# Retention: a batch's normalisation, gate and output projection done inside the tiles of the next batch

## The edit

Batch b's scaling, gating, transposes, output projection and addition for tile t are issued inside tile t of batch b+1. The first and the last batch stand outside the loop, and the last batch keeps its second phase at the end. The state product goes into the gate's bank G, and the gate of tile t is now projected within tile t, after the scores; the output projection uses the bank of v. The next batch's first two tiles are normalised, and its first tile is projected to q, k and v, in the last tile of the batch before. In the diff the removed lines, which stand in the kernel above, are left out.

```diff
@@ -1163,61 +1163,93 @@
...
+                dve.sem_inc(x_done, 1)
+                def fresh_tile(g, t):
+                    if not isinstance(g, int) or g > 1:
+                        dve.wait_ge(xnT_psum, g - 1)
                     dve.tensor_scalar(xn[:, t % 2, :], k.x[:, g, :], k.mean[:, bass.ds(g, 1)], fresh[:, bass.ds(g, 1)],
                                       ALU.subtract, ALU.mult).then_inc(xn_ready, 1)
...
+                def turn(n, t, link):
...
+                    dve.wait_ge(qk_psum, n + 1)
+                    link(dve.tensor_tensor(turned[:, :], ps[:, QK, :], turn_c[:, t, :], ALU.mult))
+                    for i in range(2):
+                        link(dve.tensor_tensor(half(part[:, :], i), half(ps[:, QK, :], 1 - i), half(turn_s[:, t, :], i), ALU.mult))
+                    dve.tensor_tensor(qk[:, t % 2, :], turned[:, :], part[:, :], ALU.add).then_inc(turned_ready, 1)
+                def squares(n, t, link):
+                    dve.wait_ge(o_ready, n + 1)
+                    link(dve.tensor_tensor(sq[:, :], o[:, t, :], o[:, t, :], ALU.mult))
+                    link(dve.tensor_reduce(ss[:, t, :], sq[:, :].rearrange("p (h d) -> p h d", h=RH), AX.X, ALU.add))
+                def roots(b, link):
+                    squares(b * TB + TB - 1, TB - 1, link)
+                    dve.tensor_scalar(ss[:, :, :], ss[:, :, :], 1.0 / DV, 1e-5, ALU.mult, ALU.add).then_inc(var_ready, 1)
+                    dve.wait_ge(root_ready, b + 1)
+                    link(dve.reciprocal(rs[:, :, :], root[:, :, :]))
+                def gated(t, link):
+                    o3 = o[:, t, :].rearrange("p (h d) -> p h d", h=RH)
+                    link(dve.tensor_tensor(o3, o3, rs[:, t, :].unsqueeze(2).to_broadcast([P, RH, DV]), ALU.mult))
+                    dve.tensor_tensor(o[:, t, :], o[:, t, :], sg[:, t, :], ALU.mult).then_inc(y_ready, 1)
+                def residual(g, t, link):
+                    link(dve.tensor_scalar(xres[:, t % 2, :], k.x[:, g, :], keep[:, bass.ds(g, 1)], offset[:, bass.ds(g, 1)], ALU.mult, ALU.add))
+                def add(g, t, bank):
+                    dve.wait_ge(out_psum, g + 1)
+                    dve.tensor_tensor(k.x[:, g, :], xres[:, t % 2, :], ps[:, bank, 0:D], ALU.add).then_inc(x_done, 1)
+                def batch(b, before, after):
                     dve.sem_clear(step)
                     link = chain(dve, step)
...
                     for t in range(TB):
...
+                        n, g = b * TB + t, (b - 1) * TB + t
+                        if before:
+                            if t == 0:
+                                roots(b - 1, link)
+                            gated(t, link)
+                        dve.wait_ge(s_psum, n + 1)
                         for r in range(2):
                             dve.tensor_tensor(attn[:, r, :, :], ps[:, S0 + r, 0:KC * P].rearrange("p (c i) -> p c i", c=KC),
                                               causal[:, :].unsqueeze(1).to_broadcast([P, KC, P]), ALU.mult).then_inc(attn_ready, 1)
+                        if t + 1 < TB or after:
+                            turn(n + 1, (t + 1) % TB, link)
+                        if t + 2 < TB or after:
+                            fresh_tile(n + 2, t)
+                        if t > 0:
+                            squares(n - 1, t - 1, link)
+                        if before:
+                            residual(g, t, link)
                         if t + 1 < TB:
...
+                            dve.wait_ge(new_psum, b * (TB - 1) + t + 1)
+                            if t > 0:
+                                link(dve.tensor_tensor(state[:, :], state[:, :], ps[:, G, 0:RV], ALU.add))
+                            dve.tensor_tensor(state[:, :], state[:, :] if t else ps[:, G, 0:RV], decay[:, :], ALU.mult).then_inc(state_ready, 1)
+                        if before:
+                            add(g, t, V)
+                fresh_tile(0, 0)
+                fresh_tile(1, 1)
+                turn(0, 0, link)
+                batch(0, False, True)
+                with hinted(dve, 1, B - 1) as b:
+                    batch(b, True, True)
+                batch(B - 1, True, False)
+                dve.sem_clear(step)
+                link = chain(dve, step)
+                roots(B - 1, link)
+                for t in range(TB + 1):
+                    if t < TB:
+                        gated(t, link)
+                    if t > 0:
+                        g = (B - 1) * TB + t - 1
+                        residual(g, t, link)
+                        add(g, t, S0 + t % 2)
+                dve.wait_ge(x_done, NT + 1)
             @block.scalar
             def _(act):
@@ -1225,44 +1257,59 @@
                 act.activation(keep[:, :], fresh[:, :], ACT.Sqrt).then_inc(fresh_root, 1)
...
+                def roots(b):
                     act.wait_ge(var_ready, b + 1)
                     act.activation(root[:, :, :], ss[:, :, :], ACT.Sqrt).then_inc(root_ready, 1)
+                def turned_out(g, t):
+                    act.wait_ge(yT_psum, g + 1)
+                    act.activation(yT[:, t % 2, :, :], ps[:, TURN, :].rearrange("p (c q) -> p c q", c=RH), ACT.Copy).then_inc(yT_ready, 1)
+                def batch(b, before, after):
                     for t in range(TB):
...
+                        n, g = b * TB + t, (b - 1) * TB + t
+                        act.wait_ge(qkT_psum, n + 1)
+                        act.activation(qkT[:, :, :], ps[:, QKT, :].rearrange("p (c q) -> p c q", c=4), ACT.Copy).then_inc(qkT_ready, 1)
+                        if before and t == 0:
+                            roots(b - 1)
+                        if t + 1 < TB or after:
+                            values(n + 1, t + 1)
+                        if before:
+                            act.wait_ge(y_ready, g + 1)
+                        act.wait_ge(g_psum, n + 1)
+                        act.activation(sg[:, t, :], ps[:, G, :], ACT.Silu).then_inc(sg_ready, 1)
+                        if before:
+                            turned_out(g, t)
+                        act.wait_ge(o_psum, n + 1)
+                        act.activation(o[:, t, :], ps[:, O, :], ACT.Copy).then_inc(o_ready, 1)
+                        if t + 2 < TB or after:
+                            turned_tile(n + 2, t)
+                turned_tile(0, 0)
+                values(0, 0)
+                turned_tile(1, 1)
+                batch(0, False, True)
+                with hinted(act, 1, B - 1) as b:
+                    batch(b, True, True)
+                batch(B - 1, True, False)
+                roots(B - 1)
+                for t in range(TB):
+                    turned_out((B - 1) * TB + t, t)
             @block.tensor
             def _(pe):
...
+                def turn_tile(g, t):
+                    pe.wait_ge(xn_ready, g + 1)
...
+                def turn_out(t):
+                    for c in range(RH):
+                        ins = pe.transpose(ps[:, TURN, c * P:(c + 1) * P], o[:, t, c * P:(c + 1) * P], k.ident[:, :])
+                    ins.then_inc(yT_psum, 1)
+                def project_out(t, bank):
+                    for c in range(RH):
+                        ins = pe.matmul(ps[:, bank, 0:D], yT[:, t % 2, c, :], wo[:, c, :], start=(c == 0), stop=(c == RH - 1))
+                    ins.then_inc(out_psum, 1)
+                def batch(b, before, after):
                     for t in range(TB):
...
+                        n, g = b * TB + t, (b - 1) * TB + t
+                        following = t + 1 < TB or after
                         pe.wait_ge(turned_ready, n + 1)
...
                         for c in range(4):
                             ins = pe.transpose(ps[:, QKT, c * P:(c + 1) * P], qk[:, t % 2, c * P:(c + 1) * P], k.ident[:, :])
                         ins.then_inc(qkT_psum, 1)
...
+                        if following:
                             pe.wait_ge(xnT_ready, (n + 2) * KC)
                             project(t + 1, QK, wqk, qk_psum)
                         pe.wait_ge(qkT_ready, n + 1)
...
                         for r in range(2):
                             for c in range(KC):
                                 rows = slice(r * DK, (r + 1) * DK)
                                 ins = pe.matmul(ps[:, S0 + r, c * P:(c + 1) * P], qkT[rows, KC + c, :], qkT[rows, c, :], start=True, stop=True)
                         ins.then_inc(s_psum, 1)
...
+                        if following:
                             pe.wait_ge(v_ready, n + 1)
+                            if before:
+                                pe.wait_ge(x_done, g + 1)
                             project(t + 1, V, wv, v_psum)
...
+                        if t > 0 or before:
+                            pe.wait_ge(sg_ready, n)
+                            pe.wait_ge(state_ready, b * (TB - 1) + t)
+                        project(t, G, wg, g_psum)
+                        if before:
```

(121 more changed lines are left out.)

## The program it belongs to

```python
x = x + retention(layernorm(x), ln_w, ln_b, Wq, Wk, Wv, Wg, g_norm_w, Wo)   # the third of eight blocks

def retention(x, ...):                        # x: (8, 1024, 256), H = 4 heads, dk = 64, dv = 128
    normed = (x - mu) * lax.rsqrt(var + EPS) * ln_w + ln_b
    q, k, v, g = normed @ Wq, normed @ Wk, normed @ Wv, normed @ Wg      # 256, 256, 512, 512 wide
    q = _rope(q, cos, sin) * dk ** (-0.5)
    k = _rope(k, cos, sin)
    def step(S, inp):                         # scan over chunks of one batch
        qn, kn, vn = inp
        attn = jnp.einsum('bhid,bhjd->bhij', qn, kn) * Dmask
        o = jnp.einsum('bhij,bhjv->bhiv', attn, vn) + jnp.einsum('bhid,bhdv->bhiv', qn * cross, S)
        S = S * gC + jnp.einsum('bhid,bhiv->bhdv', kn * kdec, vn)
        return (S, o)
    o = o * lax.rsqrt((o ** 2).mean(-1, keepdims=True) + EPS) * g_norm_w
    o = o * (g * jax.nn.sigmoid(g))
    return x + o.reshape(B, T, 2 * D) @ Wo
```

## Baseline

| | before |
|---|---|
| median of three runs | 10223.05 us |
| profiled execution | 10226.2 us |
| its span | 10224.4 us |
| mean granted TensorE clock, share of full | 0.777 |
| TensorE matmul busy in the whole span | 7387.8 us (72%) |
| VectorE busy in the whole span | 6521.5 us (64%) |
| retention, first to last batch, from the timeline | about 3202 to 4317 us |

### Profiler output for the unedited kernel

The page is one execution under the profiler, slowest core; times in us unless marked ns, Lnnn a source line. Parts: engine busy times, 40 slices in busy tenths (PEclk is TensorE's granted clock), DMA queues, the critical chain, the costliest instruction groups (busy, mean ns, idle before and its releaser), DMA issues. The chain is left out here.

```text
span 10224.4 us, 111450 instructions
## 1 busy us (share of the span) xinstructions
PE 7387.8 (72%) x31040; PEld 4223.3 (41%) x31040; DVE 6521.5 (64%) x20200; ACT 2563.6 (25%) x3956; POOL 435.8 (4%) x321
## 2 busy tenths in 40 slices
PE   6999999969987777645552556565665578898596
PEld 1333323248754444433321333333333345565464
DVE  6777777731134444455469999999999748744201
ACT  3555555621011222111110111111111123322121
POOL 0000000000000000000000000000000024300202
PEclk8999999986667988867665665566665679999598
DMA  2222222212100000000000000000000000000223
GB/s 56 27 31 27 26 26 28 24 36 103 70 0 26 0 0 0 14 0 0 6 0 1 1 1 2 2 0 2 1 0 2 21 9 37 18 0 6 90 77 95
DMA packets 154026, 220.94 MB, mean 22 GB/s; under 512 B 41653, under 2 KB 108268, under 8 KB 151542
## 3 DMA queue, kind: packets, MB, share of 16 engines
q1 hardware_dynamic: 147574, 200.16, 8.4%
q0 software_dynamic: 6144, 16.79, 0.5%
HBM read 131.27 MB, written 34.47 MB: 16 GB/s over the span
## 5 line engine op out<-in xcount | busy, mean ns | idle before, releaser
L365 DVE TENSOR_REDUCE la_mx_half<-la_pM 128x1 f32<-128x512 f32 x2048 | 1328.6, 686 | 353.6 <-PE la_pM L568 348.9
L461 ACT ACTIVATE la_pt<-la_pS 128x1024 f32<-128x1024 f32 x1024 | 1024.3, 1025 | 802.1 <-PE la_pS L602 801.8
L568 PE MATMUL la_pM<-la_kS,la_qS 96*128 96x512 bf16 x2048 | 720.1, 391 | 39.6 <-DVE la_mx_half L365 19.8
L602 PE MATMUL la_pS<-la_qS,la_kS 99*128 99x512 bf16 x2048 | 613.4, 381 | 0.6
L616 PE MATMUL la_pO<-la_pt,la_v 128*17 128x512 f32 x4096 | 539.8, 599 | 0.0
L2062 PE MATMUL ds_ps<-ds_qm,ds_past 128*128 128x128 f32 x448 | 129.6, 441 | 526.3 <-issue 508.4
L1765 DVE SCALAR_TENSOR_TENSOR ds_states<-ds_states,ds_shrink,ds_update 128x256 f32<-128x256 f32 x1024 | 488.6, 477 | 0.0
L568 PEld LDWEIGHTS la_pM<-la_kS,la_qS 96*128 96x128 bf16 x2048 | 162.2, 97 | 750.5 <-DVE la_mx_half L365 670.8
L1759 DVE SCALAR_TENSOR_TENSOR ds_update<-ds_ks,ds_vs 128x256 f32 (+1 forms) x1024 | 425.3, 415 | 0.0
L1771 DVE TENSOR_REDUCE ds_peak<-ds_states 128x1 f32<-128x256 f32 x1024 | 419.9, 410 | 0.0
L1979 PE MATMUL ds_ps<-ds_wqkv,ds_xnT 128*128 128x512 f32 (+1 forms) x512 | 321.2, 770 | 30.3 <-ACT ds_xnT L1851 30.3
(11 more groups left out here) (527 smaller groups left out, 14720.0 us busy)
## 6 DMA issues: line engine op xcount, KB each, us to landing
se_eW<-in_eW SPq DMA_DIRECT2D x32, 1024.0 KB, 6.7
se_eWg<-in_eWg SPq DMA_DIRECT2D x16, 1024.0 KB, 8.9
re_w<-in_re_w SPq DMA_DIRECT2D x16, 1024.0 KB, 9.4
la_qS<-la_qp SPq DMA_DIRECT2D x128, 96.0 KB, 2.7
la_kS<-la_kp SPq DMA_DIRECT2D x128, 96.0 KB, 3.1
mw_w<-in_mw_w SPq DMA_DIRECT2D x4, 2304.0 KB, 13.1
x_sb<-in_x SPq DMA_DIRECT2D x8, 1024.0 KB, 12.0
la_qS<-la_qp SPq DMA_DIRECT2D x128, 64.0 KB, 3.1
```

What stands on the lines that cost most here:

```text
L365: dve.tensor_reduce(mx_half[:, w // NPART, w % NPART // 8, w % 8 // 2, w % 2:w % 2 + 1], pM[:, bank, :], AX.X, ALU.max).then_inc(turn_take ...
L461: act.activation(pt[:, u % 4, :, :], pS[:, 2 * pr:2 * pr + 2, :], ACT.Exp).then_inc(p_ready, 1)
L568: pe.matmul(pM[:, bank, :], qS[0:QK_ROWS, place, t * P:(t + 1) * P], kS[0:QK_ROWS, place, half * HALF:(half + 1) * HALF], start=True, stop ...
L602: ins = pe.matmul(pS[:, 2 * pr + jj, :], kS[0:QK_ROWS + 3, place, kt * P:(kt + 1) * P], qS[0:QK_ROWS + 3, place, half * HALF:(half + 1) * ...
```

## Measured

Faster: a run takes 3.5% less time than it did.

| | before | after |
|---|---|---|
| median | 10226.36 us (4 runs) | 9872.54 us (4 runs, 9870.56 to 9886.59) |
| ratio, 95% interval | 1 | 0.9652, 0.964 to 0.9664 |
| span of the profiled execution | 10224.4 us | 9884.8 us |
| retention, first normalised tile to last addition | 1113.8 us | 765.3 us |
| a batch in the loop, start to start, mean of six | 139.2 us | 91.5 us |

The kernel became 3.5% faster. Retention alone gives 348.5 us: in the trace of before it runs from 3202.27 to 4316.09 us, in that of after from 3219.84 to 3985.18 us. It started 17.6 us later in the profiled execution of after, with the same code ahead of it; what follows it took 8.7 us less (5899.6 against 5908.3 us).

What follows compares the result with a forecast made beforehand. TensorE's own work was taken to bound each tile at 11.7 us; 56 tiles (655 us), first batch 85, last second phase 40 and about 10 for borders and start gave 790 us instead of 1115, hence 9898 us, between 9872 and 9940.

Steps and rivals of the forecast that it cites:

- The mechanism: Retention: the change takes away TensorE's 1.60 us wait for the state and hides seven of the eight second phases.
- the price of the 56 tiles that carry old work, with their borders: Retention: 56 tiles of 11.7 us, 655 us, plus about 10 us for the batch borders and the start.
- TensorE's own work then sets the tile, and VectorE fits below it: Each tile: bound by TensorE's own work at 11.7 us; VectorE's share of 7.9 us a tile fits below.
- A tile takes 11.7 us: Tile with old work, on TensorE: 11.06 - 1.60 + 0.49 + 1.75 = 11.7 us.
- The tile without old work: Tile before added work: the 11.06 us between tile starts, less 1.60 us of TensorE's wait for the state.
- The old tile's own work: Added to each TensorE tile: four transposes, 0.49 us, and an eight-matmul projection, at most 1.89 us, estimated at 1.75.
- 10 us for the batch borders and the start: Between batches and at retention's start: an allowance of about 10 us within the 790 us.
- The roots hide behind the projections: Tile 0 of a batch: the roots add a chain, which should hide behind the projections; no size given.
- 85 us for the first batch, 40 for the last second phase: Retention's ends: first batch without old tiles about 97.3 - 8 x 1.60 = 85 us; remaining last second phase 40 us.
- The term for the state's wait: Each tile: 1.60 us of TensorE's wait goes, because the state product no longer shares the q and k transposes' bank.
- The way in which it would have been slower, new waits in TensorE's order of 2 us a tile: Loop tiles: 11.06 us plus 5.0 of phase and some 2 of waiting, 18.1 us; 10250 us in all; slower, chance 0.03.

## Afterwards

### Why the prediction was right in its direction and mechanism, and too small in its size

The kernel went from 10226.36 to 9872.54 us, a ratio of 0.9652 (0.964 to 0.9664). The forecast was 9898 us, from 790 us for the retention stage; the stage took 765.3 us, so that the sum was 25 us too long. The mechanism held. The step that failed is the price of the 56 tiles that carry old work, with their borders: it was put at 665 us and measured 636.9 us. A tile put at 11.7 us took 11.44, and borders put at 10 us cost nothing on balance.

- **Main cause: seven of eight second phases disappear into the tiles of the next batch.** A second phase kept TensorE for some 45 us on short chains: ahead of the first tile TensorE waited 5.15 us for VectorE, and in six of the others 1.91 us each for VectorE's gating, which stood behind an addition, which waited for TensorE's last projection. The same TensorE work costs 2.16 us in a tile, 17.3 us a batch. With everything as changed but the second phase put back behind its own tiles, the kernel took 10077.11 us (ratio 0.9833), and the 64 tiles spanned 195.3 us more than as changed, of 345.2 us in all. The Trainium skill, page "Perfetto Trace Analysis", section "Optimization Strategy", says that where regimes with different contended engines follow each other, interleaving them may help. The trace agrees that interleaving helps, though no engine was full in the second phase: TensorE was busy for 26.8 and VectorE for 15.5 of 40.0 us. A batch of the changed kernel has TensorE busy for 90.03 of 91.29 us and VectorE for 62.57.
- **The rest: bank and projections ahead.** The state product's own bank, put into the old kernel alone, took the way from the first tile's start to the last one's down from 1048.8 us by 86.7 us (time ratio 0.9904). Projecting the next batch's first tile ahead, with the gate projected in its own tile and VectorE's new order, took off another 63.2 us, which no run splits further.
- **"TensorE's own work then sets the tile, and VectorE fits below it": right.** Tile starts stand 11.44 us apart, with no idle time on TensorE between them, and VectorE waits 1.08 us for the scores that it masks.
- **"A tile takes 11.7 us": mis-sized, it took 11.44.** The tile without old work was put at 11.06 - 1.60 = 9.46 us; the old kernel with the bank alone measured 9.28 us. The 1.60 us was the idle time that the row gave behind the modelled end of the last matmul. From start to start the state product was followed by the next transposes after 2.62 us with the wait and after 0.86 us without it, 1.76 us, and the rest of the tile gave 0.03 us more. The old tile's own work was put at 0.49 + 1.75 = 2.24 us and measured 0.43 + 1.73 = 2.16 us. Together that is 0.26 us too much, some 14 us for 56 tiles.
- **"10 us for the batch borders and the start": too much.** In the loop a first tile has no product with an old state, a last tile makes no state product, and the last tile of all, with nothing to project ahead, took 7.7 us. Seven batches with their borders took 636.9 us (from 3302.98 us to the end of the last projection in the tiles, 3938.11 + 1.73 = 3939.84 us), less than 56 x 11.44 = 640.6 us. Tiles and borders had been put at 665 us, 28 us too much.
- **"The roots hide behind the projections": the roots did, what they bring to ScalarE did not.** The first old tile of a batch was gated 1.7 us before TensorE transposed it. But TensorE then waited 1.26 us for ScalarE, which by its rows was loading the gate's function table again, 1.28 us, after the square root had loaded another.
- **"85 us for the first batch, 40 for the last second phase": 83.1 and 45.3 us.** The 85 us took off eight waits of 1.60 us; a batch has seven, the first of 0.87 us, 10.5 us in all. The 40 us were a window that cut the phase short: from first scaling to last addition that phase took 42.0 us. The one that is left took 42.4 us, and 2.9 us of an addition, squares and roots stand ahead of it. The errors cancel in part: 28 + 2 - 5 = 25 us is the whole miss.
- **The term for the state's wait was right in the sum but is not the bank's alone.** The prediction took the wait off all 56 tiles because the bank is free. With the bank put back into the changed kernel a tile of the loop still took 11.44 us; the first batch paid 10.8 us and the last one 0.8 us. The old tile's projection now fills the time in which the state is made.
- **The way in which it would have been slower, new waits in TensorE's order of 2 us a tile, did not show.** One wait of 1.26 us a batch is left.
- **The clock is a part, not the cause.** With idle matmuls that keep TensorE busy through the old second phases, the granted clock there rose to 1.00 from between 0.65 and 0.79, and the time fell by 57 us (ratio 0.9938, 0.9921 to 0.9954); first to last tile 49.3 us. A phase took 34.1 us instead of 42.3, from its first scaling to its last addition. For seven phases that is 56.3 us, under a third of the 195.3 us that hiding them gave.

### What to carry to other kernels

Where a stage ends each batch with a phase of short chains between engines, look for an engine that is solidly busy elsewhere in the batch, put the phase's work for the last batch into its queue there, and price it by that engine's time from start to start, here 2.16 us a tile instead of over 5 in a phase of its own. Gains of the parts do not add: a free bank was worth 87 us while nothing else stood behind the state product, and 11.5 us once other work did. Price a wait that will go by the starts of instructions, with a stretch that lacks it beside it, since the idle time in a row of TensorE begins at a modelled end: the row here said 1.60 us, and 1.79 us a tile came back.

### What the runs showed of the hardware

A matmul that nobody needs can shorten a kernel: ten of them ahead of a second phase and four in each of its tiles kept the granted clock at 1.00 (2.4 GHz) through the phase, where it had been 0.65 to 0.79, and the projection of a tile went from up to 3.62 to 1.89 us busy. The kernel's ratio was 0.9938 (0.9921 to 0.9954). Part of the gain came back: the clock now fell just behind the phase, to 0.50 (1.2 GHz) from 3491 to 3493 us.

The lower clock came back there with short waits alone. In the old phase it was 1.00 from 3458 to 3462 us and 0.50 from 3464 to 3466 us, and from 3448 us on TensorE had no wait longer than 1.91 us, one in each tile. The Trainium skill, page "TensorE: Matmul & The Clock Gate", section "HAM oscillation — how this bites in real kernels", describes a loop whose waits between groups of matmuls bring the clock down each round. The trace agrees in that the phase with waits had 0.65 to 0.79 and the same phase with the waits filled 1.00; here the waits were for VectorE.

A change of ScalarE's function table, from the square root's to the gate's, took 1.28 us, and it stood ahead of a copy for which TensorE waited 1.26 us.
